# A graph layer and an adjacency-masked attention layer in float32: the last work of batch 0's layer 0 is moved into the first step of the main loop

### Which function is being tuned?

```python
h = maximum(layernorm(x), 0)                       # x: (8, 1024, 256), adj: (8, 1024, 1024)
x = x + (adj @ (h @ W + b)) / adj.sum(-1)          # layer 0
h = maximum(layernorm(x), 0)
q, k, v = h @ Wq.T + bq, h @ Wk.T + bk, h @ Wv.T + bv
w = adj * exp(q @ k.T)                             # layer 1
x = x + (w / w.sum(-1)) @ v
```

### What does the change do?

Batch 0's `y(0,3)` with its `layer0_end(0,3)` leaves the part ahead of the loop and stands at step 0, position 2. `h(0,2)` moves from (1,1) to (1,3), `h(0,3)` from (1,3) to (2,1), `z(0,2)` from (2,2) to (2,3), `z(0,3)` from (3,1) to (3,2). Row sum (1,0) moves from ahead of the loop to step 1. Tile 19 is transposed ahead of the loop and its high and low parts come earlier in step 0. `h0_relu(1,4)`, `h1_relu(0,2)`, `rstd_x1(0,3)` and `add_b0(1,0)` come later in step 0, `h1_relu(0,3)` in step 1.

```diff
--- before.py
+++ after.py
@@ -28,9 +28,10 @@
         (3, 1): ("v", 0, 4), (4, 1): ("v", 0, 5), (4, 3): ("v", 0, 6), (5, 2): ("v", 0, 7)}
 
 
-FIRST = {(0, 1): None, (0, 3): None, (1, 1): ("h", 0, 2), (1, 3): ("h", 0, 3), (2, 2): ("z", 0, 2),
-         (3, 1): ("z", 0, 3), (3, 3): ("v", 0, 4), (4, 1): None, (4, 2): ("v", 0, 5), (4, 3): None,
-         (5, 1): ("v", 0, 6), (5, 2): None, (5, 3): ("v", 0, 7), (6, 1): None, (6, 2): ("y", 1, 0)}
+FIRST = {(0, 1): None, (0, 2): ("y", 0, 3), (0, 3): None, (1, 3): ("h", 0, 2), (2, 1): ("h", 0, 3),
+         (2, 2): None, (2, 3): ("z", 0, 2), (3, 1): None, (3, 2): ("z", 0, 3), (3, 3): ("v", 0, 4),
+         (4, 1): None, (4, 2): ("v", 0, 5), (4, 3): None, (5, 1): ("v", 0, 6), (5, 2): None,
+         (5, 3): ("v", 0, 7), (6, 1): None, (6, 2): ("y", 1, 0)}
 LAST = {(1, 3): None, (2, 1): ("z", 0, 2), (2, 2): None, (3, 1): ("z", 0, 3), (3, 3): ("v", 0, 4)}
 
 
@@ -41,7 +42,7 @@
 XB = {11: (2, 0), 13: (2, 1), 1: (1, 2), 5: (1, 3)}
 X1B = {8: (1, 0), 9: (1, 1), 0: (0, 2), 2: (0, 3)}
 
-SUMS_FIRST = {1: [], 2: [(1, 1)]}
+SUMS_FIRST = {1: [(1, 0)], 2: [(1, 1)]}
 H0_FIRST = {0: None, 1: (1, 5)}
 XB_FIRST = {0: (1, 1), 1: None, 2: (1, 2)}
 STATS = {3: (0, 2), 4: (2, 4), 8: (4, 6), 10: (6, 8)}
@@ -338,7 +339,6 @@
             load_nat(1, 0)
             load_nat(1, 1)
             load_rows(6)
-            load_nat(1, 2)
 
             for b in range(B):
                 for t in range(TILES):
@@ -455,8 +455,7 @@
             add_bv(0, 1)
             adj_lo(18)
             rstd_x1(0, 2)
-            add_b0(1, 0)
-            rstd_x1(0, 3)
+            adj_lo(19)
 
             for b in range(B):
                 for t in range(TILES):
@@ -469,10 +468,12 @@
                     if t in (4, 10) and b + 2 < B:
                         rstd_x(b + 2, 0 if t == 4 else 1)
                     if b == 0 and t == 0:
-                        adj_lo(19)
+                        rstd_x1(0, 3)
                     n = TILES * (b + 1) + t + AHEAD
                     if n < TILES * B:
                         adj_lo(n)
+                    if b == 0 and t == 0:
+                        add_b0(1, 0)
                     if t in (6, 14) and b + 1 < B:
                         rstd_x1(b + 1, 0 if t == 6 else 2)
                     xb = planned(XB, XB_FIRST, b, t)
@@ -613,8 +614,6 @@
             adj_hi(18)
             h0_relu(1, 2)
             h0_relu(1, 3)
-            row_sums(1, 0)
-            h0_relu(1, 4)
 
             for b in range(B):
                 for t in range(TILES):
@@ -627,7 +626,7 @@
                     act.activation(score_bank(b, t), score_bank(b, t), ACT.Exp,
                                    bias=gk[:, t % KT:t % KT + 1]).then_inc(exp_ready, 1)
                     if b == 0 and t == 0:
-                        h1_relu(0, 2)
+                        adj_hi(19)
                     if t in (7, 15) and b + 1 < B:
                         h1_relu(b + 1, 0 if t == 7 else 2)
                     side_hi(side_at(b, t, 1))
@@ -638,12 +637,14 @@
                     if b == B - 1:
                         act.wait_ge(pv_done, nth(TILES, b, t - 4))
                     act.activation(hi[:, w], pf[:, t % 2], ACT.Copy).then_inc(p_hi_ready, 1)
-                    if b == 0 and t == 0:
-                        adj_hi(19)
+                    if b == 0 and t == 1:
                         h1_relu(0, 3)
                     n = TILES * (b + 1) + t + AHEAD
                     if n < TILES * B:
                         adj_hi(n)
+                    if b == 0 and t == 0:
+                        h0_relu(1, 4)
+                        h1_relu(0, 2)
                     side_hi(side_at(b, t, 2))
                     for later, k in planned(SUMS, SUMS_FIRST, b, t) or []:
                         if b + later < B:
@@ -891,8 +892,8 @@
             invert_sums(0, 1)
             layer0_end(0, 2)
             h0_split(1, 2)
-            layer0_end(0, 3)
             h0_split(1, 3)
+            transpose_tile(19)
 
             for b in range(B):
                 for t in range(TILES):
@@ -908,8 +909,6 @@
                                       ALU.mult).then_inc(p_ready, 1)
                     if t in H0_AHEAD and b + H0_AHEAD[t][0] < B:
                         h0_split(b + H0_AHEAD[t][0], H0_AHEAD[t][1])
-                    if b == 0 and t == 0:
-                        transpose_tile(19)
                     n = TILES * (b + 1) + t + AHEAD
                     if n < TILES * B:
                         dve.wait_ge(p_ready, nth(TILES, b, t))
@@ -1172,7 +1171,6 @@
             side(("v", 0, 2))
             side(("v", 0, 3))
             side(("y", 0, 2))
-            side(("y", 0, 3))
             aggregate(16)
             aggregate(17)
```

### What does the profiler show before the change?

The page is one execution under the profiler, slowest core; times in us unless marked ns, Lnnn a source line. Parts: engine busy times, 40 slices in busy tenths (PEclk is TensorE's granted clock), DMA queues, the critical chain, the costliest instruction groups (busy, mean ns, idle before and its releaser), DMA issues.

```text
span 715.5 us, 12497 instructions
## 1 busy us (share of the span) xinstructions
PE 699.8 (98%) x4230; PEld 621.5 (87%) x4230; DVE 454.1 (63%) x1132; ACT 475.4 (66%) x864; POOL 461.9 (65%) x429
## 2 busy tenths in 40 slices
PE   5998999999999999999999999999999999999997
PEld 5886988989988898888988888898888989888897
DVE  6997666756766666665766756676666754735432
ACT  5678767676766667676676676767776676745443
POOL 5968676676666766576676666766677575653443
PEclk9999999999999999999999999999999999999999
DMA  9996655066542466344662555425755145300101
GB/s 227 251 214 149 175 126 142 31 148 148 148 118 58 120 148 179 87 102 116 155 159 60 118 146 146 127 56 124 188 131 140 38 116 121 85 5 1 30 24 36
DMA packets 99711, 83.93 MB, mean 117 GB/s; under 512 B 8768, under 2 KB 91968, under 8 KB 99648
## 3 DMA queue, kind: packets, MB, share of 16 engines
q1 hardware_dynamic: 98464, 82.35, 47.1%
q10 hardware_dynamic: 1184, 0.79, 0.4%
HBM read 74.71 MB, written 8.39 MB: 116 GB/s over the span
## 4 chain that ended last, share of the span: by engine, by line
PE 89%; ACT 1%; DVE 1%; issue 1%; POOL 0%; DVEq 0%; ACTq 0%
PE att L937 8%; PE att L935 8%; PE att L936 8%; PE agg L935 8%; PE agg L937 8%; PE agg L936 8%; PE bank_s L935 7%; PE bank_s L937 7%; PE bank_s L936 7%; PE bank_t L935 6%; PE bank_t L937 6%; PE bank_t L936 6%; PE bank_t L1113 2%; ACT h L535 0%; DVE xs L739 0%
## 5 line engine op out<-in xcount | busy, mean ns | idle before, releaser
L467 POOL TENSOR_TENSOR lo<-pf,hi 128x512 fp32r<-128x512 f32 x128 | 166.1, 1297 | 186.8 <-ACT hi L640 186.6
L401 POOL TENSOR_TENSOR lo<-a_t,hi 128x512 fp32r<-128x512 f32 x124 | 160.5, 1296 | 6.0 <-ACT hi L508 4.9
L907 DVE TENSOR_TENSOR pf<-bank_s,a_t 128x512 f32<-128x512 f32 x118 | 81.3, 689 | 103.9 <-ACT bank_s L627 103.3
L937 PE MATMUL att<-v_hi,lo 128*128 128x258 f32 x512 | 144.4, 282 | 0.0
L935 PE MATMUL att<-v_hi,hi 128*128 128x258 f32 x512 | 144.2, 282 | 0.0
L936 PE MATMUL att<-v_lo,hi 128*128 128x256 f32 x512 | 144.1, 281 | 0.0
L627 ACT ACTIVATE bank_s<-bank_s,gk 128x512 f32<-128x512 f32 x118 | 77.9, 660 | 87.8 <-PE bank_s L937 86.6
L640 ACT ACTIVATE hi<-pf 128x512 fp32r<-128x512 f32 x128 | 80.8, 631 | 65.2 <-DVE pf L907 61.5
L936 PEld LDWEIGHTS att<-v_lo,hi 128*128 128x128 f32 x512 | 96.5, 189 | 4.3
L935 PEld LDWEIGHTS att<-v_hi,hi 128*128 128x128 f32 x512 | 96.3, 188 | 4.3
L937 PEld LDWEIGHTS att<-v_hi,lo 128*128 128x128 f32 x512 | 96.7, 189 | 0.0
(11 more groups left out here) (181 smaller groups left out, 1456.5 us busy)
## 6 DMA issues: line engine op xcount, KB each, us to landing
rows<-in_adj_dram SPq DMA_DIRECT2D x124, 256.0 KB, 4.7
nat<-in_adj_dram SPq DMA_DIRECT2D x240, 128.0 KB, 2.7
xs<-in_x_dram SPq DMA_DIRECT2D x60, 128.0 KB, 4.0
out_dram<-xs SPq DMA_DIRECT2D x60, 128.0 KB, 2.4
rows<-in_adj_dram SPq DMA_DIRECT2D x6, 128.0 KB, 3.7
xs<-in_x_dram SPq DMA_DIRECT2D x4, 64.0 KB, 2.7
xs<-in_x_dram ACTq DMA_DIRECT2D x4, 64.0 KB, 2.9
rows<-in_adj_dram ACTq DMA_DIRECT2D x2, 128.0 KB, 3.5
```

The source lines that it names most:

```text
L401: pool.tensor_tensor(lo[:, adj_buf(n)], a_t[:, n % RING], hi[:, adj_buf(n)], ALU.subtract).then_inc(a_lo_ready, 1)
L467: pool.tensor_tensor(lo[:, w], pf[:, t % 2], hi[:, w], ALU.subtract).then_inc(p_lo_ready, 1)
L907: dve.tensor_tensor(pf[:, t % 2], score_bank(b, t), a_t[:, (TILES * b + t) % RING], ALU.mult).then_inc(p_ready, 1)
L937: return pe.matmul(dst, l_lo, r_hi, start=False, stop=stop)
```

### What were the times without the change?

| what | us |
|---|---|
| launches, median of 3 | 717.45 |
| the profiled execution, its time / its span | 717.26 / 715.5 |
| PE busy / DVE / ACT / POOL, of the span | 98% / 63% / 66% / 65% |
| granted TensorE clock, mean | 1.0 of full speed |
| all PE waits on other engines from 0 to 120 us: at the start / in the first two steps | 7.1 + 0.3 / 1.5 + 0.6 + 0.6 (and one of 0.7) |
| PE: `y(0,3)` | 51.48 to 52.92 |
| PE: aggregates 16 and 17 | 52.92 to 55.67 |
| PE: scores of step 0 / aggregate 18 | from 55.67 / from 57.05 |
| PE: scores of step 1 / `h(0,2)` / aggregate 19 / values of step 0 | from 60.05 / 62.32 / 63.59 / 65.03 |
| POOL: low part of tile 17 / of tile 18 | 52.14 to 53.43 / 54.90 to 56.20 |
| DVE: `h0_split(1,2)` | 56.21 to 56.62 |
| ACT: exponential of step 0 | 58.03 to 58.66 |
| DVE: `layer0_end(0,3)` from its first to its last instruction | 56.54 to 59.07 |
| POOL: `rstd_x1(0,3)` | 59.15 to 60.24 |

### What was predicted before the run?

TensorE was taken to bound the kernel; waits of 0.6 + 0.4 + 2.7 + 2.4 = 6.1 us replace 2.7, about 3.3 slower, taken as 3.0: predicted 720.4 us, range 718.6 to 722.0.

### Did it help?

The kernel needs nearly the same time, 0.49% more.

The changed kernel took 721.12 us (median of 6 runs, 719.74 to 721.81) and the kernel before 717.50 (6 runs, 717.14 to 717.92): ratio 1.0049, 95% interval 1.0036 to 1.0062, so about 3.6 us slower. The profiled execution took 721.61 us with a span of 719.8, against 717.26 and 715.5.

What follows compares the result with a forecast made beforehand.

Steps and rivals of the forecast that it cites:

- the first aggregates: Loop start on TensorE: aggregate 17 waits about 0.6 us for GpSimd's low part, aggregate 18 about 0.4 for that of h0(1,2).
- The move of y: Step 0: y(0,3), 1.4 us, fills the time of the exponential and product, removing TensorE's 1.5 us wait for that product.
- The wait at h(0,2): TensorE waits 2.7 us for h1_relu(0,3), behind the late layer 0 end and GpSimd's rstd; h(0,2) can start near 66.4.
- 0.7 us for this wait if nothing but y holds the chain: Smaller case at h(0,2): the wait is 0.7 us, not 2.7, if only y itself holds the chain.
- The wait at h(0,3): TensorE waits 2.4 us for the low part of h(0,2), 4.3 us behind h1_relu(0,3) against 1.8 of TensorE work.
- at full clock: Whole kernel: TensorE is busy for 98% of the span at full clock, so the time moves only by its waits.
- no idle time after these steps: After the loop's start: TensorE has no idle time later that could take up the added waits.

### Why was the prediction right?

The forecast was 720.4 us, slower, by a sum of TensorE's waits around the start of the loop: 6.1 us of them (0.6 and 0.4 at the first aggregates, 2.7 at `h(0,2)`, 2.4 at `h(0,3)`) in place of 2.7. Measured were 721.12 us against 717.50, and 5.4 us of waits. The direction and the two places were right; the terms are partly right by luck. The difference is 3.4, written down as 3.3 and then taken as 3.0 without a reason.

**The main cause.** TensorE bounds the kernel, and the change replaced 2.7 us of its waits at the loop's start by 5.4 us: 2.7 of the 3.6 us lost. Two waits make this up.

- At `h(0,2)`, 1.7 us. The layer 0 end (VectorE's last step of layer 0) now starts at 61.36 us, behind a split that waits for ScalarE's late `h0_relu(1,4)`. It holds up the product of step 1 on VectorE, that holds up its copy on ScalarE, and so `h1_relu(0,3)`, the input of `h(0,2)`, runs at 64.74 us instead of 61.19. With the layer 0 end ahead of that split alone the wait fell to 0.7 and the kernel took 719.47 us.
- At `h(0,3)`, 2.7 us. The copy of `h(0,2)` stands behind tile 21, a row sum and `h0_relu(1,5)` on ScalarE, and behind `h0_split(1,5)` on VectorE. With the row sum alone put one step later the wait fell to 1.4 us and the kernel took 719.75.

With the layer 0 end ahead of the split and the copy ahead of its queue the kernel took 718.93 us. The rest of the loss is in part the clock: with both waits filled by matmuls that nothing reads, the kernel took 720.56, 0.6 us less than the changed kernel.

**The move of y did what was forecast.** The prediction said that `y(0,3)` fills the time in which step 0's exponential and product run, and the wait of 1.5 us for that product did vanish. With y and its layer 0 end alone put back the wait returned with 1.7 us, the waits summed to 6.2 us, and the kernel took 722.12 us. That it is slower than the whole change is shown by the waits; the intervals of the two times overlap.

**The first aggregates: 1.0 forecast, 0.8 measured, by luck.** The prediction took 0.6 us at aggregate 17 for GpSimd's low part and 0.4 at aggregate 18. Measured was one wait of 0.8, at aggregate 17, and it ended with VectorE's `h0_split(1,1)` (53.62 to 54.00), which the prediction had not looked at; GpSimd's low part was done at 53.65.

**The wait at h(0,2): 2.7 forecast, 1.7 measured.** The prediction followed the chain from the late layer 0 end on VectorE over GpSimd to `h1_relu(0,3)`, and had that end near 66.4; its own terms (61.4 + 2.5 + 1.1 + 1.1) give 66.1. It ended at 65.82, since the layer 0 end took 2.2 us and not 2.5. TensorE reached `h(0,2)` at 64.17, some 0.4 us later than counted. This term was the most over-sized.

**A second chain lies behind the first.** The prediction also gave 0.7 us for this wait if nothing but y holds the chain. With the layer 0 end right behind y (at 59.77 and not at 61.36 us) the wait was 0.7, but not for y: GpSimd's part was then done at 63.14 us, and `h1_relu(0,3)` started at 63.50, behind ScalarE's own row of `h0_relu(1,4)`, `h1_relu(0,2)`, the exponential of step 1 and the copy of its product. So of the 1.7 us, 1.0 is the layer 0 end's and 0.7 is left to ScalarE's order.

**The wait at h(0,3): 2.4 forecast, 2.7 measured, by two errors that cancel.** The prediction counted 4.3 us from the end of `h1_relu(0,3)` to the end of the low part, 3.6 of them on ScalarE and 0.65 on VectorE, less 1.8 of TensorE's work (which is 2.5, not 2.4). Measured were 4.6 (65.82 to 70.44). ScalarE took 3.0 of them and not 3.6, since its operations start before the ones ahead have ended. VectorE took 1.6 and not 0.65: `h0_split(1,5)` was in front of the low part for 1.37 us, with GpSimd at work beside it. At the 0.42 us that such a split takes with GpSimd idle the wait would be about 0.9 us shorter, which is an estimate from these rows that no run tested.

**What was missing: the clock.** The prediction counted waits only, "at full clock". In the profiled execution the granted clock fell to half near the end of the second wait and stayed there for some 3 us, and `h(0,3)` with aggregate 20 took 3.16 us in place of 1.79. The forecast's 6.1 us of waits were 5.4, and the clock's 1.4 in that execution more than filled the gap, so the time came out close partly by two errors that cancel. The Trainium skill names in "TensorE: Matmul & The Clock Gate", Part 1 on the clock gate, two states of the clock, 1.2 and 2.4 GHz, and says that the lower one is the default and activity releases it. The trace agrees on the two levels: 0.50 in the records from 70 to 73, 1.00 before 69.5 and after 73.5. The same part says that the point at which the clock rises after a cold start varies from run to run. What varies here is another thing, whether the clock falls at all: three of six executions of the changed kernel show a mean clock of 0.998 or less.

**Nothing is given back later.** As the prediction said, TensorE has no idle time after these steps that could take the loss up: from 100 us on either trace has one wait of 0.2 us, so what is lost in step 1 is in the time at the end.

**What is left open.** With the layer 0 end and the copy of `h(0,2)` both moved up, TensorE's waits are 3.0 us, 0.3 more than before the change, and the profiled span is still 1.4 us longer (716.9 against 715.5). Of that, 0.55 us is lateness that execution already had when TensorE came to `y(0,2)` (50.51 against 49.96 us), ahead of everything that was edited; its wait at the very start was 7.9 us and not 7.1. Another 0.55 us is not accounted for by the rows of waits. Nor is it shown how much of the changed kernel's loss GpSimd's share in the long split makes up.

### What carries over to other kernels?

When an operation is moved to fill a wait, follow what comes out of it: the engine that made its input in time before now has its work in a new order, and on the engine that bounds the kernel each thing ahead of the critical copy is a wait. Here a wait of 1.5 us was filled, and one of 0.6 went with it, and the kernel lost 3.6 us, with no instruction added. Follow the copy over every engine that it passes: on ScalarE the queue was shorter than the sum of its listed durations, on VectorE one operation in front took three times its usual time. Taking one item out of such a queue gives its length only until the next engine's queue becomes the wait: with the copy moved ahead the wait of 2.7 us went, and 0.9 us of waiting for GpSimd and 0.6 more for VectorE's low parts came.

### What did the hardware show that was not expected?

- Two waits of 1.7 and 2.7 us, with some 2 us of TensorE's work between them, came ahead of a stretch at half the granted clock in some executions and not in others. The clock's mean was 0.998 or less in 3 of 6 executions of the changed kernel, in 2 of 9 with the first wait cut to 0.7 and the second at 2.5, and in 2 of 4 with waits of 1.7 and 2.6: 7 of 19. It was so in none of 4 with the waits filled, none of 21 (6, 5 and 10) in the three kernels whose wait at `h(0,3)` was 1.4 or less, and none of the 28 of the kernel before that ran beside them. Only the changed kernel's trace shows where the clock fell. The executions with the lower mean were slower than the others of their kernel by 1.4 us (mean of three against mean of three), 1.6 (720.96 against 719.33) and 2.0 (723.14 against 721.17).
- Matmuls that only fill a wait kept the clock up (1.00 from 70 to 74 us), and TensorE's next operation started within 0.15 us of its old time. They brought no time beyond the clock's.
- VectorE's split of 128x256 elements (two operands, both in SBUF) ended just behind the GpSimd operation beside it. In the trace of the changed kernel 15 of them began with nothing running on GpSimd and took 0.41 to 0.43 us. 43 began while a GpSimd operation ran, and 42 of these ended 0.27 to 0.30 us after that operation did, whether this made them 0.4 or 1.50 us long; the one other began together with its GpSimd operation, took 0.38 us, and GpSimd took 1.54 us, 1.3 being usual. The kernel before and the six made from the changed one show the same, and `h0_split(1,5)` is one case of it in each. No run took a GpSimd operation away to see.
